# Convolution sums of VectorE held in PSUM and split into halves, in an RG-LRU and expert layer

## The chip, the cores and the metric

The kernel runs on one core of one Trainium2 chip. The metric is the time of one execution on the device in microseconds; of the kernel before, three runs gave a median of 131.0 us (130.85 to 131.06). Beside them stands one execution that the hardware profiler recorded.

## The reference

The input is x, 16 sequences of 256 tokens with 128 features, all fp32. The result is x plus two branches that both start from a layer norm of x:

```python
xn = layernorm(x)
# branch 1: a gated linear recurrence
xc  = causal depthwise conv(xn, 4 taps) + conv_b     # per feature, along a sequence, zeros in front
r   = sigmoid(xc @ W_r.T + b_r)
i   = sigmoid(xc @ W_i.T + b_i)
a   = sigmoid(log_a) ** (8 r)
h_t = a_t * h_(t-1) + sqrt(1 - a_t^2) * (i_t * xc_t)  # along each sequence
o   = h @ W_out.T ;  attn = o * rsqrt(mean(o^2) + 1e-6) * gamma
# branch 2: a mixture of 8 experts, each token goes to the best one
p   = softmax(xn @ Wr) ; e = argmax(p)                # at most 512 tokens per expert, in order
ffn = p[e] * (relu(xn @ W1[e]) @ W2[e])               # zero for tokens past an expert's 512
out = x + attn + ffn
```

The change is in the convolution. Token l of a sequence gets conv_b plus four products: its own value with the last tap, and those of tokens l-1, l-2 and l-3 with the taps before. The first one, two or three tokens of each sequence lack the products that would reach in front of it.

## The kernel before, in words

The 4096 tokens are cut into 8 halves of 512 tokens (HT), two to a chunk of 1024 (TC); a half holds two sequences. The convolution and the recurrence work on buffers with the 128 features on the partitions and the tokens along the free dimension: xnT (the normalised input), xc (the convolved one), dec, inp and sca (gates and scales). All these lie in SBUF, 16 KB a partition each. PSUM has eight banks of 512 fp32 columns.

Each engine has its own program, written out in order; semaphores join them.

- After the layer norm and the routing, POOL issues indirect DMAs, one for each 128 rows: gathers of an expert's tokens into xn_tok (L384, four for an expert) and scatters of its results into y_rows (L391). The order is: gathers for experts 0 to 3, then the scatters of expert 0, the gathers of expert 4, the scatters of expert 1, and so on (L398 to L405). A scatter waits for y_done, which the copy of the expert's result from PSUM into SBUF raises (evict, L977).
- PE convolves halves 0 and 1 as matmuls with diagonal matrices (conv, L463). Then, for expert e, `turn` transposes the gathered tokens into xg_bank, `up` multiplies them with W1 in three passes (L545 to L547: the weights and the tokens are each split into a rounded part and a rest), and `down` multiplies with W2 (L558). `up(e)` waits for the rest of the tokens (xg_lo_done) and of the weights (w_lo_done). In between stand the gates of a chunk (L492, `gates`) and the projections with W_out (L574), by the plans PE_AT and PE_AFTER (L283 to L285): gates of chunk 1 after expert 0's `down`, of chunk 2 after expert 1's, of chunk 3 after expert 2's.
- ACT copies, rounds (lead, columns), applies tanh, exp, square and relu, in the order of ACT_AT and ACT_AFTER.
- DVE does the routing, and then the convolution of halves 2 to 7, in chunks (convolve, L925, called by taps_of_chunk, L1001). Its order there (L1005 to L1016) is: the taps of chunk 1; weights_rest(1), L910; columns_rest(0), L943, which waits for ACT's rounded tokens of expert 0; the taps of chunks 2 and 3; then, for each expert, columns_rest of the next expert, the stages of DVE_AT (for expert 0: gated0, L960, and clip0, L949), evict (L980), and the stages of DVE_LATE. PE's `up(1)` needs columns_rest(1), and POOL's first scatter needs evict(0), so both come behind the taps of chunk 3 in DVE's order.

In `convolve`, the own token's product and the bias go into xc by one tensor_scalar over the 1024 columns (L932); each of the other three taps is a scalar_tensor_tensor (L936) that adds to xc the product of xnT shifted by one, two or three tokens, over all but the first tokens of the four sequences (1020, 1016 and 1012 columns). Each of them waits for the one before by conv_dve. `convolved` (L265) is what PE's gates and DVE's gated wait on before they read xc. `driven` is PSUM bank 7; DVE's recurrence `recur` (L963) writes its driving term there, and before that the bank held logits and small sums of the routing.

Of the kernel before, what the change touches and what calls it, by code (L numbers as in the profile page):

```python
# [9 lines left out]
ALU = mybir.AluOpType  # L10
# [4 lines left out]
B, L, D = 16, 256, 128  # L15
# [7 lines left out]
HT = T // NH  # L23
# [5 lines left out]
TAPS = 4  # L29
# [14 lines left out]
def rglru_moe_kernel(nc, x, params, gamma, weights, xn_rows, y_rows, out):  # L44
# [14 lines left out]
    with ExitStack() as ctx:  # L59
        def sb(name, shape, dt=F32):  # L60
            return ctx.enter_context(nc.sbuf_tensor(name, shape, dt))
# [4 lines left out]
        def sem(name):  # L66
            return ctx.enter_context(nc.semaphore(name))

        par = sb("par", [P, NPAR])
# [5 lines left out]
        xnT = sb("xnT", [P, T])  # L75
        xc = sb("xc", [P, T])
# [74 lines left out]
        driven = bank[7]  # L151
# [61 lines left out]
        conv_mm = sem("conv_mm")  # L213
        conv_act = sem("conv_act")
        conv_dve = sem("conv_dve")
        gate_mm = sem("gate_mm")
        gate_free = sem("gate_free")
        decay_done = sem("decay_done")
# [35 lines left out]
        PE_CONV = 2  # L254
# [10 lines left out]
        def convolved(eng, n):  # L265

            if n < PE_CONV:
                eng.wait_ge(conv_act, n + 1)
            else:
                eng.wait_ge(conv_dve, TAPS * (n // 2))  # L270


        LOW_STARTS = (0, 10, 20, 28)
# [134 lines left out]
        def _(pe):  # L408
# [75 lines left out]
            def gate_half(c, i):  # L484
                n = 4 * c + i
                convolved(pe, 2 * c + i % 2)
                if n >= 2:
                    pe.wait_ge(gate_free, n - 1)
                else:
                    pe.wait_ge(xnT_done, NH)  # L490
                w = WR_T if i < 2 else WI_T
                mm(gate[n % 2][:, :], par[:, w:w + D], xc[:, c * TC + (i % 2) * HT:c * TC + (i % 2 + 1) * HT],  # L492
                   start=True, stop=True).then_inc(gate_mm, 1)
# [278 lines left out]
        def _(dve):  # L772
            v = nc.vector
# [148 lines left out]

            taps = [0]

            def convolve(first, last):  # L925
                cols = slice(first * HT, last * HT)
                src = xnT[:, cols].rearrange("d (s l) -> d s l", l=L)
                dst = xc[:, cols].rearrange("d (s l) -> d s l", l=L)
                for back in range(TAPS):
                    k = CONV_W + TAPS - 1 - back  # L930
                    if back == 0:
                        ins = v.tensor_scalar(xc[:, cols], xnT[:, cols], par[:, k:k + 1],  # L932
                                              par[:, CONV_B:CONV_B + 1], ALU.mult, ALU.add)
                    else:
                        dve.wait_ge(conv_dve, taps[0])
                        ins = v.scalar_tensor_tensor(dst[:, :, back:], src[:, :, 0:L - back], par[:, k:k + 1],  # L936
                                                     dst[:, :, back:], ALU.mult, ALU.add)
                    ins.then_inc(conv_dve, 1)
                    taps[0] += 1

# [14 lines left out]
            def gated(c):  # L955
                dve.wait_ge(gate_free, 4 * c + 4)
                convolved(dve, 2 * c)
                convolved(dve, 2 * c + 1)
                for half in halves(c):
                    last = v.scalar_tensor_tensor(inp[:, half], inp[:, half], 1.0, xc[:, half], ALU.add, ALU.mult)  # L960
                last.then_inc(gated_done, 1)
# [37 lines left out]
                v.tensor_tensor(x_tok[:, cols], x_tok[:, cols], obank[n][:, :], ALU.add).then_inc(sum_done, 1)  # L999

            def taps_of_chunk(c):  # L1001
                convolve(2 * c, 2 * c + 2)

            names = {"gated": gated, "clip": clip, "recur": recur, "rows": rows, "rest": weights_rest}
            dve.wait_ge(xnT_done, NH)  # L1005
            taps_of_chunk(1)
            weights_rest(1)
            columns_rest(0)
            taps_of_chunk(2)
            taps_of_chunk(3)  # L1010
            for e in range(E):
                if e + 1 < E:
# [6 lines left out]
            for n in range(NH):  # L1019
                dve.wait_ge(y_in[n], 16)  # L1020
                dve.wait_ge(sum_done, n + 1)
                if n % 2 == 0:
                    for t in range(4 * n, 4 * n + 4):
                        cols = slice(t * D, (t + 1) * D)
                        last = v.scalar_tensor_tensor(ybuf[:, cols], ybuf[:, cols], prob[:, t:t + 1], x_tok[:, cols],
                                                      ALU.mult, ALU.add)
                else:
                    cols = slice(n * HT, (n + 1) * HT)
                    dve.wait_ge(weighed, 4 * (n // 2 + 1))
                    last = v.tensor_tensor(ybuf[:, cols], ybuf[:, cols], x_tok[:, cols], ALU.add)  # L1030
# [31 lines left out]
```

## Time and profile before

| | before |
|---|---|
| median of three runs | 131.0 us |
| the profiled execution | 130.56 us, of which span 128.7 us |
| busy: PE, DVE, ACT, POOL | 105.6, 95.9, 92.2, 82.5 us |
| L936, the three taps in xc | 9 instructions, 11.5 us busy, mean 1277 ns |
| L384 gathers; L391 scatters | 32 of 1063 ns; 32 of 988 ns |
| chain that ended last, by engine | PE 57%, DVE 8%, ACT 8%, DMA 8%, POOL 8%, issue 5% |

The span runs from the first instruction to the last; the execution's own time has 1.86 us around it. Busy times of different engines lie beside each other and do not add up to the span. The chain is followed back from the last instruction, at each step to what released it or to the instruction before it on its engine.

### The profile page before, as it was taken

The page shows a single profiled execution, that of the slowest core. Times are in us where ns is not written, and L with a number is a line of the kernel's source. Part 1 is how long each engine was busy: PE and PEld are TensorE (multiplying, and loading weights), DVE is VectorE, ACT ScalarE, POOL GpSimd, SP SyncE. Part 2 cuts the span into 40 slices and gives each one's busy share as a digit, 9 for nine tenths or more (in the row PEclk, how much of TensorE's full clock was granted, in tenths as well). Part 3 has the DMA queues.
Part 4 walks back from the last instruction along what each step waited for, and adds up shares of the span by engine and source line. Part 5 has one row for each costly group of instructions (what it writes and reads, how often), then busy time and mean ns, then how long its engine had stood idle before and what let it go on. Part 6 is the DMA issues. An engine that isn't in the chain of part 4 may idle for free.

```text
span 128.7 us, 2081 instructions
## 1 busy us (share of the span) xinstructions
PE 105.6 (82%) x676; PEld 86.2 (67%) x676; DVE 95.9 (75%) x215; ACT 92.2 (72%) x211; POOL 82.5 (64%) x107
## 2 busy tenths in 40 slices
PE   4998999999798999999999999999999997300000
PEld 4997997744366748938947989989699896300000
DVE  6388859989899990291098269999998959993980
ACT  2378699954587479969968999979973795913730
POOL 8966794048787887787887787878787877700000
PEclk9999999999999999999999999999999999955555
DMA  3994999922354373611621351212111111149997
GB/s 59 318 290 79 345 385 402 406 88 61 65 206 112 136 207 71 207 43 46 188 76 41 69 196 46 61 41 61 50 56 42 64 41 64 41 107 321 343 342 212
DMA packets 14363, 19.27 MB, mean 150 GB/s; under 512 B 1681, under 2 KB 10129, under 8 KB 14353
## 3 DMA queue, kind: packets, MB, share of 16 engines
q1 hardware_dynamic: 7968, 12.65, 30.2%
q0 software_dynamic: 2048, 4.20, 11.1%
q10 hardware_dynamic: 4336, 2.30, 6.8%
q8 instruction: 5, 0.08, 0.3%
q14 instruction: 6, 0.04, 0.1%
HBM read 10.76 MB, written 8.39 MB: 149 GB/s over the span
## 4 chain that ended last, share of the span: by engine, by line
PE 57%; DVE 8%; ACT 8%; DMA 8%; POOL 8%; issue 5%; POOLq 1%; SPq 1%; DVEq 0%; ACTq 0%
PE bank L558 17%; PE bank L492 9%; POOL xn_tok L384 6%; PE bank L545 5%; PE bank L547 4%; PE bank L546 4%; PE bank L424 4%; DMA dec<-y_rows 4%; ACT sq L722 3%; PE bank L574 3%; PE bank L412 3%; PE bank L532 3%; DMA xn_tok<-xn_rows,idx_in 2%; PE bank L436 2%; DMA y_rows<-xn_tok,idx_out 2%
## 5 line engine op out<-in xcount | busy, mean ns | idle before, releaser
L384 POOL DMA_INDIRECT xn_tok<-xn_rows,idx_in x32 | 34.0, 1063 | 15.8 <-issue 9.4
L391 POOL DMA_INDIRECT y_rows<-xn_tok,idx_out x32 | 31.6, 988 | 10.1 <-issue 9.7
L558 PE MATMUL bank<-w_raw,h_sb 128*128 128x128 f32 x256 | 29.9, 275 | 0.0
L558 PEld LDWEIGHTS bank<-w_raw,h_sb 128*128 128x128 f32 x256 | 29.2, 192 | 0.0
L708 ACT ACTIVATE h_sb<-bank 128x512 f32<-128x512 f32 x32 | 18.9, 597 | 4.8 <-PE bank L547 2.8
L492 PE MATMUL bank<-xc,par 128*128 128x512 f32 x32 | 15.5, 603 | 0.0
L545 PE MATMUL bank<-xg_hi,w_split 128*128 128x512 f32 x32 | 14.4, 449 | 0.3 <-ACT h_sb L708 0.3
L910 DVE TENSOR_TENSOR w_split<-w_raw,w_split 128x512 fp32r<-128x512 f32 x8 | 5.5, 684 | 11.7 <-ACT w_split L653 11.7
L547 PE MATMUL bank<-xg_hi,w_split 128*128 128x512 f32 x32 | 12.6, 393 | 0.0
L546 PE MATMUL bank<-xg_lo,w_split 128*128 128x512 f32 x32 | 12.5, 391 | 0.0
L936 DVE SCALAR_TENSOR_TENSOR xc<-xnT,par,xc 128x1020 f32<-128x1020 f32 (+2 forms) x9 | 11.5, 1277 | 0.3
L361 POOL TENSOR_SCALAR xn_tok<-x_tok,rstd,nmr 128x128 f32<-128x128 f32 x19 | 8.7, 473 | 3.4 <-DVE nmr L804 3.3
L973 DVE TENSOR_TENSOR_SCAN xnT<-dec,bank 128x256 f32<-128x256 f32 x16 | 10.1, 674 | 0.3
L722 ACT ACTIVATE sq<-bank 128x128 f32<-128x128 f32 x32 | 8.8, 274 | 2.0 <-PE bank L574 1.2
L492 PEld LDWEIGHTS bank<-xc,par 128*128 128x128 f32 x32 | 5.2, 189 | 7.2 <-issue 5.5
L574 PE MATMUL bank<-par,xnT 128*128 128x128 f32 x64 | 8.4, 276 | 1.2 <-DVE x_tok L999 1.2
L996 DVE SCALAR_TENSOR_TENSOR bank<-bank,rms,gam 128x128 f32<-128x128 f32 x32 | 9.1, 353 | 0.3
L574 PEld LDWEIGHTS bank<-par,xnT 128*128 128x128 f32 x64 | 7.9, 191 | 1.6 <-issue 1.4
L754 ACT ACTIVATE dec<-dec,prob 128x128 f32<-128x128 f32 x16 | 5.1, 389 | 5.3 <-DMA dec<-y_rows 5.2
L424 PE MATMUL bank<-w_router,dec 128*128 128x128 f32 x64 | 8.5, 278 | 0.5 <-ACT dec L622 0.5
L424 PEld LDWEIGHTS bank<-w_router,dec 128*128 128x128 f32 x64 | 7.8, 191 | 0.7 <-ACT dec L622 0.7
L675 ACT ACTIVATE dec<-bank,half_b 128x512 f32<-128x512 f32 x8 | 5.5, 687 | 3.7 <-PE bank L492 3.7
(117 smaller groups left out, 203.7 us busy)
## 6 DMA issues: line engine op xcount, KB each, us to landing
w_raw<-in_weights SPq DMA_DIRECT2D x8, 512.0 KB, 3.6
y_rows<-sca SPq DMA_DIRECT2D x4, 512.0 KB, 5.7
dec<-y_rows SPq DMA_DIRECT2D x8, 256.0 KB, 4.8
xn_rows<-xn_tok SPq DMA_DIRECT2D x3, 512.0 KB, 4.2
x_tok<-in_x SPq DMA_DIRECT2D x4, 256.0 KB, 6.2
x_tok<-in_x ACTq DMA_DIRECT2D x2, 512.0 KB, 8.0
out<-dec SPq DMA_DIRECT2D x4, 256.0 KB, 3.3
out<-dec ACTq DMA_DIRECT2D x4, 256.0 KB, 3.3
```

Of the source, the lines that this page charges most:

```text
L384: g.indirect_dma_start(gathered[:, s * D:(s + 1) * D], None, xn_rows, bass.IndirectOffsetOnAxis(ap=idx_in[:, s:s + 1], axis=0)).then_inc(g ...
L391: g.indirect_dma_start(y_rows, bass.IndirectOffsetOnAxis(ap=idx_out[:, s:s + 1], axis=0), gathered[:, s * D:(s + 1) * D], None).then_inc(s ...
L424: last = mm(LOGITS[group][:, o:o + D], xT[:, t * P:(t + 1) * P], w_router[:, :], start=True, stop=True)
L492: mm(gate[n % 2][:, :], par[:, w:w + D], xc[:, c * TC + (i % 2) * HT:c * TC + (i % 2 + 1) * HT], start=True, stop=True).then_inc(gate_mm, 1)
L545: mm(b, w_hi(e)[:, w], xg_hi[:, :], start=True, stop=False)
L546: mm(b, w_hi(e)[:, w], xg_lo[:, :], start=False, stop=False)
L547: mm(b, w_lo(e)[:, w], xg_hi[:, :], start=False, stop=True).then_inc(h_mm, 1)
L558: last = mm(tile_of(e, s), h_sb[:, k * CAP + s * P:k * CAP + (s + 1) * P], w_raw[:, e, F + k * D:F + (k + 1) * D], start=(k == 0), stop=(k ...
L574: last = mm(obank[n][:, i * D:(i + 1) * D], hs[:, t * P:(t + 1) * P], par[:, WO_T:WO_T + D], start=True, stop=True)
L708: a(h_sb[:, k * CAP:(k + 1) * CAP], hbank[n % 3][:, :], ACT.Relu).then_inc(h_done, 1)
L722: a(sq[:, :], obank[n][:, i * D:(i + 1) * D], ACT.Square, accum_out=ssq[:, t:t + 1]).then_inc(ssq_done, 1)
L936: ins = v.scalar_tensor_tensor(dst[:, :, back:], src[:, :, 0:L - back], par[:, k:k + 1], dst[:, :, back:], ALU.mult, ALU.add)
```

## The change

VectorE's convolution works on a half at a time instead of a chunk, and keeps the sum in `driven`, bank 7 of PSUM. The tensor_scalar of 512 columns writes there, and the taps of one and two tokens back read and write there. The last tap reads its sum from PSUM and writes xc in SBUF, over all but the first three tokens of the two sequences. Those 2 x 3 tokens, which the last tap leaves out, are copied from PSUM to xc by a small tensor_copy ahead of it, on a new semaphore edges_done. From the second half on, the tensor_scalar waits for the half before, as both use the bank. `convolved` counts halves in place of chunks, and the copies too. A chunk takes ten instructions in place of four.

```diff
--- before.py
+++ after.py
@@ -213,6 +213,7 @@
         conv_mm = sem("conv_mm")
         conv_act = sem("conv_act")
         conv_dve = sem("conv_dve")
+        edges_done = sem("edges_done")
         gate_mm = sem("gate_mm")
         gate_free = sem("gate_free")
         decay_done = sem("decay_done")
@@ -267,7 +268,8 @@
             if n < PE_CONV:
                 eng.wait_ge(conv_act, n + 1)
             else:
-                eng.wait_ge(conv_dve, TAPS * (n // 2))
+                eng.wait_ge(conv_dve, TAPS * (n - PE_CONV + 1))
+                eng.wait_ge(edges_done, n - PE_CONV + 1)
 
 
         LOW_STARTS = (0, 10, 20, 28)
@@ -922,19 +924,33 @@
 
             taps = [0]
 
-            def convolve(first, last):
-                cols = slice(first * HT, last * HT)
-                src = xnT[:, cols].rearrange("d (s l) -> d s l", l=L)
-                dst = xc[:, cols].rearrange("d (s l) -> d s l", l=L)
+            def convolve(n):
+
+
+                cols = slice(n * HT, (n + 1) * HT)
+
+                def by_sequence(buf):
+                    return buf.rearrange("d (s l) -> d s l", l=L)
+
+                src, acc, dst = by_sequence(xnT[:, cols]), by_sequence(driven[:, :]), by_sequence(xc[:, cols])
                 for back in range(TAPS):
                     k = CONV_W + TAPS - 1 - back
                     if back == 0:
-                        ins = v.tensor_scalar(xc[:, cols], xnT[:, cols], par[:, k:k + 1],
+                        if n > PE_CONV:
+                            dve.wait_ge(conv_dve, taps[0])
+                            dve.wait_ge(edges_done, n - PE_CONV)
+                        ins = v.tensor_scalar(driven[:, :], xnT[:, cols], par[:, k:k + 1],
                                               par[:, CONV_B:CONV_B + 1], ALU.mult, ALU.add)
+                    elif back < TAPS - 1:
+                        dve.wait_ge(conv_dve, taps[0])
+                        ins = v.scalar_tensor_tensor(acc[:, :, back:], src[:, :, 0:L - back], par[:, k:k + 1],
+                                                     acc[:, :, back:], ALU.mult, ALU.add)
                     else:
+
                         dve.wait_ge(conv_dve, taps[0])
+                        v.tensor_copy(dst[:, :, 0:back], acc[:, :, 0:back]).then_inc(edges_done, 1)
                         ins = v.scalar_tensor_tensor(dst[:, :, back:], src[:, :, 0:L - back], par[:, k:k + 1],
-                                                     dst[:, :, back:], ALU.mult, ALU.add)
+                                                     acc[:, :, back:], ALU.mult, ALU.add)
                     ins.then_inc(conv_dve, 1)
                     taps[0] += 1
 
@@ -999,7 +1015,8 @@
                 v.tensor_tensor(x_tok[:, cols], x_tok[:, cols], obank[n][:, :], ALU.add).then_inc(sum_done, 1)
 
             def taps_of_chunk(c):
-                convolve(2 * c, 2 * c + 2)
+                convolve(2 * c)
+                convolve(2 * c + 1)
 
             names = {"gated": gated, "clip": clip, "recur": recur, "rows": rows, "rest": weights_rest}
             dve.wait_ge(xnT_done, NH)
```

## Rows read from the trace of the kernel before

**Rows 1.** The chain of waits in order of time: start us, us, what

```profile
47.52 0.23 PE bank L545
...
106.93 0.61 DVE xn_tok L985 x3
107.60 0.96 POOL y_rows L391
```

**Rows 2.** Timeline of POOL: start us, us, engine, line, operation, count [idle before, releaser]

```profile
27.20 1.16 POOL L384 DMA_INDIRECT xn_tok<-xn_rows,idx_in  x1 [6.35 <-DVE idx_out L893]
...
41.73 1.71 POOL L384 DMA_INDIRECT xn_tok<-xn_rows,idx_in  x1 [0.31 <-issue]
...
47.62 1.02 POOL L384 DMA_INDIRECT xn_tok<-xn_rows,idx_in  x1 [0.30 <-issue]
49.24 0.99 POOL L391 DMA_INDIRECT y_rows<-xn_tok,idx_out  x1 [0.60 <-issue]
```

**Rows 3.** Timeline of DVE, 22 to 53 us

```profile
26.11 0.19 DVE L892 TENSOR_SCALAR idx_in<-bank 128x32 int32<-128x32 f32 x1 [0.41 <-PE bank L518]
26.22 0.18 DVE L893 TENSOR_TENSOR idx_out<-bank,dump 128x32 int32<-128x32 f32 x1
...
29.18 0.96 DVE L932 TENSOR_SCALAR xc<-xnT,par 128x1024 f32<-128x1024 f32 x1
30.17 3.90 DVE L936 SCALAR_TENSOR_TENSOR xc<-xnT,par,xc 128x1020 f32<-128x1020 f32 x3
33.99 0.69 DVE L910 TENSOR_TENSOR w_split<-w_raw,w_split 128x512 fp32r<-128x512 f32 x1
35.22 0.69 DVE L943 TENSOR_TENSOR xg_lo<-bank,xg_hi 128x512 fp32r<-128x512 f32 x1 [0.54 <-ACT xg_hi L702]
35.83 0.83 DVE L932 TENSOR_SCALAR xc<-xnT,par 128x1024 f32<-128x1024 f32 x1
...
40.50 0.81 DVE L932 TENSOR_SCALAR xc<-xnT,par 128x1024 f32<-128x1024 f32 x1
41.35 3.90 DVE L936 SCALAR_TENSOR_TENSOR xc<-xnT,par,xc 128x1020 f32<-128x1020 f32 x3
45.16 0.69 DVE L943 TENSOR_TENSOR xg_lo<-bank,xg_hi 128x512 fp32r<-128x512 f32 x1
...
47.75 0.67 DVE L980 COPY xn_tok<-bank 128x512 f32<-128x512 f32 x1
51.94 0.69 DVE L910 TENSOR_TENSOR w_split<-w_raw,w_split 128x512 fp32r<-128x512 f32 x1 [3.52 <-ACT w_split L653]
```

**Rows 4.** Timeline of PE and its weight loads (PEld), 22 to 50 us

```profile
35.96 0.54 PE L545 MATMUL bank<-xg_hi,w_split 128*128 128x512 f32 x1
...
39.60 0.65 PE L532 MATMUL bank<-ident,xn_tok 128*128 128x128 f32 x4 [0.56 <-DMA xn_tok<-xn_rows,idx_in]
...
46.95 0.79 PE L545 MATMUL bank<-xg_hi,w_split 128*128 128x512 f32 x1
...
46.92 0.19 PEld L545 LDWEIGHTS bank<-xg_hi,w_split 128*128 128x128 f32 x1 [0.24 <-issue]
```

**Rows 5.** Groups by line and form: names, shapes, count | busy us, mean ns | idle

```profile
L996 DVE SCALAR_TENSOR_TENSOR bank<-bank,rms,gam 128x128 f32<-128x128 f32 x32 | 9.1, 353 | 0.3
...
L969 DVE TENSOR_TENSOR bank<-inp,sca 128x512 f32<-128x512 f32 x8 | 5.5, 693 | 0.1
...
L960 DVE SCALAR_TENSOR_TENSOR inp<-inp,xc 128x512 f32<-128x512 f32 x8 | 5.2, 691 | 0.1
...
L1025 DVE SCALAR_TENSOR_TENSOR dec<-dec,prob,x_tok 128x128 f32<-128x128 f32 x16 | 4.5, 348 | 0.9 <-DMA dec<-y_rows 0.9
...
L985 DVE COPY xn_tok<-bank 128x128 f32<-128x128 f32 x4 | 0.9, 283 | 0.0
```

**Rows 6.** Windows: us, busy us of PE, PEld, DVE, ACT, POOL, granted clock, DMA

```profile
32.00:34.00 2.00, 1.18 (x4) 0.36 (x4) 1.96 (x3) 1.37 (x2) 1.39 (x3) 1.00 0.12 33
```

**Rows 7.** Line L384: duration ns min/median/max, first and last start us

```profile
L384 POOL DMA_INDIRECT xn_tok<-xn_rows,idx_in x32: 943/1005/1714, 27.2 to 90.5; - x32
```

## The prediction

> **What bounds the kernel now.** I read the chain of waits first, then VectorE's (DVE's) timeline from 22 to 53 us, because all of the change lies in the stretch where DVE convolves, then the durations by line and form, and last the rows of TensorE (PE) and GpSimd (POOL) just behind that stretch.
>
> The chain [rows 1] runs through PE at 47.52, in the second expert's first matmul, and comes out at the end in two DVE and POOL rows: the last experts' copies at 106.93, and a scatter at 107.60. From there four scatters, the read-back and the last sums follow. So two engines must be watched: PE, which is on the chain through the experts, and POOL, whose queue of indirect DMAs the chain joins at the end. POOL is as full as PE: its rows follow each other with 0.30 us between them [rows 2], 64 of them from 27.20 on, and the one at 107.60 starts after the same 0.30 us as its neighbours. What makes POOL late behind 49.24 is therefore not caught up again, unless its rows get shorter.
>
> DVE [rows 3] convolves halves 2 to 7 in three chunks of 1024 columns: one tensor_scalar (0.96, 0.83, 0.81 us) and three scalar_tensor_tensor (3.90 us together). A chunk costs 4.81 us from 29.18 to 33.99 and 4.67 from 35.83 to 40.50. It goes without idle time from 29.18 to 48.42 but for 0.54 us at 35.22, where it waits for ACT. Behind the last chunk stand the subtraction for expert 1 (45.16 to 45.85), gated0, clip0 and the copy of expert 0's result (47.75 to 48.42). The first lets PE begin expert 1, the last lets POOL begin expert 0's scatters. Behind them DVE has 3.52 us of idle time before 51.94, so only these two consumers can feel the convolutions.
>
> Their slack is small. PE's weight load for expert 1 comes at 46.92 after an issue gap [rows 4], 1.07 us behind the subtraction's end. POOL's first scatter comes at 49.24 [rows 2]; the gather ahead of it ends at 48.64, the copy at 48.42.
>
> **The change, part by part.** Three chunks of four instructions become six halves of five: a tensor_scalar of 512 columns from SBUF to PSUM, two scalar_tensor_tensor on PSUM, a copy of six columns from PSUM, and a scalar_tensor_tensor from PSUM to SBUF. Work per column is the same, so what is paid is fixed cost: 12 instructions of about 1000 columns go, 24 of about 512 and 6 tiny ones come.
>
> The scalar_tensor_tensor: 512 columns in SBUF take 691 ns [rows 5], and the old form 1.28 us for about 1020 (a third of 3.90, less the wait). On PSUM there is no row of 512. At 128 columns, L996 with input and output in PSUM takes 353 ns, L1025 all in SBUF 348; at 512, L969 writes PSUM in 693. So the place costs nothing that these rows show. Bounds: 0.64 us (half of 1.28) and 0.83: from L996 and L969 a column costs 0.885 ns ((693 - 353) / 384), so the old form has 0.38 us that do not go with its columns, and with 508 columns that makes 0.83 if all of it comes back. I take 0.70, near L960, which has the length, the operation and two such operands.
>
> The tensor_scalar: the old one does 1024 columns in 0.83, which is under half the time per column of a 512-column copy with PSUM on one side (L980 at 47.75 in [rows 3], 0.67 us). Bounds: 0.42 (half of 0.83) and 0.69 (L969, which writes PSUM). I take 0.68, between these two rows that have PSUM in them.
>
> The copy of six columns: bounds 0.11, by which the small L893 follows the small L892 (26.11 to 26.22 in [rows 3]), and 0.32, that of the 128-column copy L985 (0.283) and a wait. I take 0.11, start to start, since the last tap does not wait for the copy and six columns are nearer to L892's 32 than to 128.
>
> A wait for DVE's own result costs 0.035 a time (0.96 and 3.90 us end at 0.03 and 0.07 more than their instructions). In a half there are three. The wait added ahead of the next half's tensor_scalar, because the PSUM bank is used again, is one more and replaces an overlap of 0.08; behind it in the queue are only the next half and what follows it. The waits for the small copies on PE and in gated0 cost nothing: halves 2 and 3 are done by 35.1, PE wants them at 43.8. Bank 7 last held logits, which DVE itself has read by then, and its next user is DVE's first recurrence, in DVE's own order, so no one is kept from it.
>
> A half: 0.68 + 3 x 0.70 + 3 x 0.035 + 0.11 = 2.995 us (bounds 2.56 and 3.61). The first chunk: 2 x 2.995 + 0.035 - 0.08 = 5.945, so it ends at 35.13 in place of 33.99. The weights' subtraction (0.61) and expert 0's (0.61) follow at once, since ACT's input was there by 35.22: chunk 2 starts at 36.35, 0.52 late. PE's expert 0 is as late, which its 0.56 us of waiting for a gather at 39.60 [rows 4] just takes in. Chunks 2 and 3: 4 x 2.995 + 3 x 0.035 - 0.08 = 12.005, so the subtraction for expert 1 starts at 48.35 in place of 45.16: 3.19 late (bounds 0.92 and 6.85).
>
> On PE: the subtraction ends at 49.04, the first matmul starts 0.05 later, as the one at 35.96 did behind the subtraction of 35.22, and takes 0.54, as there: done at 49.63. Before it was done at 47.74 (46.95 + 0.79). PE is 1.89 us late from there on. The pause of some 1.5 us does not change the clock: between 32 and 34 PE was busy 1.18 of 2.00 us, and the granted clock stayed at 1.00 [rows 6], the 2.4 GHz level.
>
> On POOL: the copy ends at 51.61. The scatter starts between 0.30 (the usual gap) and 0.90 later (the gather at 27.20, which had waited for DVE's idx_in of 26.11 to 26.30). I take 0.40, near the gap of all later rows: 52.01, against 49.24, so 2.77 late. That exceeds PE's 1.89, the two met at 107.60, and I know of nothing that shortens POOL's queue in between: the end moves by 2.77 us (0.40 to 6.9 with the ends of all bounds).
>
> The profiled execution took 130.56 us (span 128.7 and 1.86 around it): 133.33 after. The median of the runs shown is 0.44 above it, and so is the forecast: 133.8 us.
>
> The Trainium skill has a rule that speaks harder against this change. Its page Perfetto Trace Analysis (Optimizing Scalar/DVE Operations) puts the access overhead of a DVE instruction at about 60 ns on SBUF and 125 on PSUM. The rows differ: 353 against 348 ns for L996 and L1025. By the page's 65 ns, four instructions a half and six halves would add 1.56 us, an estimate that makes 135.3.
>
> **The rivals.** First: PSUM is dearer than the rows of 128 columns show, since no row has a chain in which each instruction reads the PSUM columns that the last one wrote. With 0.75 for each tap and 0.15 for the copy, a half costs 3.185 us, the subtraction comes 1.14 us later still, and the time is 134.9. L969, after whose PSUM result the scan starts within 0.03 us, speaks against it.
>
> Second: POOL catches up. Of its gathers [rows 7] the median is 1005 ns and the longest 1714. One at 41.73 takes 1.71 while DVE runs the taps of chunk 3, on two SBUF operands, from 41.35 on. If fewer of the later ones meet such instructions in their new places, POOL gains back up to the 0.88 us by which PE is the less late, and then PE's path sets the end: 1.89 us, 132.9. It can also lose as much (134.7), as the meetings are a matter of phase.
>
> Third, on the other side: the conflict between the two engines is the price of the old form. DVE's second operand now comes from PSUM, the gathers no longer wait, and the taps don't either. Place: 27.2 to 48.6, where 16 gathers take 21.44 us; at the shortest, 0.943 + 0.30, they take 19.9. POOL is then free at 47.1, and scatter 0 starts 0.30 behind the copy, at 48.72 in place of 49.24: 0.52 gained, 130.5. It needs DVE to be no later than now, so a half of 2.33 us; up to 2.46 there is no loss. With 0.42 for the tensor_scalar a tap would have to take under 0.61 us, less than half the old one with half the columns. The row of 1.71 speaks for the conflict, L960's 691 ns against so short a tap. The Trainium skill says on this: an instruction of DVE with at most one SBUF input, outside the two-port modes, does not contend with GpSimd (SBUF — State Buffer, Who interferes with whom). I expect the shorter gathers, but idle time after them.
>
> **How the numbers follow.** The forecast, POOL late by about 2.77: 66%. Dearer PSUM (134.9 and above): 12%. PE's path alone, or a half of 2.7 to 2.8 us (132.3 to 132.9): 15%. The ends of all bounds together, a change within 0.2% (0.26 us, about what a measurement of this kernel can tell from none): 4%. The third rival: 3%. The range of 132.5 to 135.0 holds the forecast with the phase of POOL's rows to both sides, PE's path, and most of the dearer PSUM. Faster by over 0.2% 3%, within 4%, slower 93%.
>
> **What would show it.** In the profile after: the new tensor_scalar at 0.68 and the taps at 0.70 us, halves about 3.0 apart; the subtraction for expert 1 at about 48.3; a wait of PE for it of about 1.5 us; POOL idle for 4 us or so before its first scatter, released by DVE's copy; PE's granted clock at 1.00 through 49 us; gathers before 49 us all near 0.95. Wrong it would be if the taps on PSUM were under 0.61, if the first scatter came before 50 us, or if POOL's rows behind it shrank by more than 1 us in sum.

## The result and the profile after

The changed kernel took 135.41 us (median of ten runs, 134.85 to 136.15), the kernel before, on the same chip, 131.12 (130.85 to 131.66). The ratio is 1.033, with a 95% interval of 1.030 to 1.036: slower by 4.3 us. The forecast was slower by 2.8, to 133.8 us, and the time lies 0.4 above the range's upper end of 135.0. The direction was right; the size was not.

The page of the profile after (span; busy us, share and count by engine; the chain's shares; two groups by line: busy us, mean ns, idle):

```profile
span 133.6 us, 2107 instructions
...
PE 106.4 (80%) x676; PEld 86.7 (65%) x676; DVE 100.3 (75%) x233; ACT 92.3 (69%) x211; POOL 81.1 (61%) x107
...
PE 53%; DVE 23%; ACT 6%; DMA 5%; issue 4%; POOL 3%; POOLq 1%; SPq 1%; DVEq 0%; ACTq 0%
...
L386 POOL DMA_INDIRECT xn_tok<-xn_rows,idx_in x32 | 32.3, 1008 | 15.9 <-issue 9.4
L393 POOL DMA_INDIRECT y_rows<-xn_tok,idx_out x32 | 32.0, 1000 | 16.0 <-issue 8.8
```

DVE's share of the chain has grown from 8% to 23%: the convolutions are on the chain now. DVE's timeline after, the first half of chunk 1, the two subtractions, and the end of the last half:

```profile
29.13 0.80 DVE L942 TENSOR_SCALAR bank<-xnT,par 128x512 f32<-128x512 f32 x1
29.97 1.54 DVE L946 SCALAR_TENSOR_TENSOR bank<-xnT,par,bank 128x510 f32<-128x510 f32 x2
31.55 0.17 DVE L951 COPY xc<-bank 128x6 f32<-128x6 f32 x1
31.63 0.73 DVE L952 SCALAR_TENSOR_TENSOR xc<-xnT,par,bank 128x506 f32<-128x506 f32 x1
32.39 0.81 DVE L942 TENSOR_SCALAR bank<-xnT,par 128x512 f32<-128x512 f32 x1
...
36.15 0.68 DVE L959 TENSOR_TENSOR xg_lo<-bank,xg_hi 128x512 fp32r<-128x512 f32 x1
...
49.06 0.73 DVE L952 SCALAR_TENSOR_TENSOR xc<-xnT,par,bank 128x506 f32<-128x506 f32 x1
49.71 0.69 DVE L959 TENSOR_TENSOR xg_lo<-bank,xg_hi 128x512 fp32r<-128x512 f32 x1
...
52.12 0.69 DVE L996 COPY xn_tok<-bank 128x512 f32<-128x512 f32 x1
```

A half takes 3.26 us from start to start (29.13 to 32.39), where 3.03 were forecast (2.995 and the wait of 0.035 ahead of the next). Expert 1's subtraction starts at 49.71, 4.55 us later than in [rows 3], and the copy of expert 0's result ends at 52.81 in place of 48.42. What follows on PE and on POOL:

```profile
36.88 0.50 PE L547 MATMUL bank<-xg_hi,w_split 128*128 128x512 f32 x1 [0.78 <-DVE xg_lo L959]
...
39.74 0.60 PE L534 MATMUL bank<-ident,xn_tok 128*128 128x128 f32 x4
...
50.46 0.50 PE L547 MATMUL bank<-xg_hi,w_split 128*128 128x512 f32 x1 [2.86 <-DVE xg_lo L959]
```

```profile
43.61 0.94 POOL L386 DMA_INDIRECT xn_tok<-xn_rows,idx_in  x1 [0.30 <-issue]
...
46.10 0.94 POOL L386 DMA_INDIRECT xn_tok<-xn_rows,idx_in  x1 [0.30 <-issue]
53.62 0.99 POOL L393 DMA_INDIRECT y_rows<-xn_tok,idx_out  x1 [6.58 <-DVE xn_tok L996]
...
115.91 0.96 POOL L393 DMA_INDIRECT y_rows<-xn_tok,idx_out  x1 [0.30 <-issue]
```

Against [rows 4], PE's expert 0 is 0.9 us late, and its wait for a gather takes that in (39.74 against 39.60). Expert 1's first matmul ends 3.22 us later (50.96 against 47.74). Against [rows 2], POOL's first scatter comes 4.38 us later; the last one comes at 115.91, 4.52 later than in the timeline of before:

```profile
111.39 0.95 POOL L391 DMA_INDIRECT y_rows<-xn_tok,idx_out  x1 [0.30 <-issue]
```

The 48 scatters and gathers from the one to the other take as long as before: 62.29 us from first to last start, against 62.15. The span grew by 4.9 us; the last 0.4 of that lies in the read-back behind the last scatter.

### The profile page after: what moved, and what is told of

It reads as the page before. It is cut to its first block, busy times and chain, and to the rows that moved or that the text cites. A ratio compares the mean times of both kernels' runs of the same rounds, so it can differ in the third digit from the quotient of the medians.

```text
span 133.6 us, 2107 instructions
## 1 busy us (share of the span) xinstructions
PE 106.4 (80%) x676; PEld 86.7 (65%) x676; DVE 100.3 (75%) x233; ACT 92.3 (69%) x211; POOL 81.1 (61%) x107
## 4 chain that ended last, share of the span: by engine, by line
PE 53%; DVE 23%; ACT 6%; DMA 5%; issue 4%; POOL 3%; POOLq 1%; SPq 1%; DVEq 0%; ACTq 0%
PE bank L560 13%; DVE bank L946 7%; PE bank L426 6%; PE bank L494 5%; PE bank L547 5%; PE bank L549 4%; PE bank L548 4%; DMA dec<-y_rows 4%; DVE bank L942 4%; ACT sq L724 3%; PE bank L438 3%; PE bank L576 3%; PE bank L414 3%; DVE xc L952 2%; POOL y_rows L393 2%
## 5 line engine op out<-in xcount | busy, mean ns | idle before, releaser
L386 POOL DMA_INDIRECT xn_tok<-xn_rows,idx_in x32 | 32.3, 1008 | 15.9 <-issue 9.4
L547 PEld LDWEIGHTS bank<-xg_hi,w_split 128*128 128x128 f32 x32 | 6.0, 188 | 7.5 <-DVE xg_lo L959 5.8
L946 DVE SCALAR_TENSOR_TENSOR bank<-xnT,par,bank 128x510 f32<-128x510 f32 (+1 forms) x12 | 9.0, 753 | 0.4
L426 PEld LDWEIGHTS bank<-w_router,dec 128*128 128x128 f32 x64 | 8.3, 202 | 0.2 <-ACT dec L624 0.2
```

Source lines behind the costliest of these rows:

```text
L386: g.indirect_dma_start(gathered[:, s * D:(s + 1) * D], None, xn_rows, bass.IndirectOffsetOnAxis(ap=idx_in[:, s:s + 1], axis=0)).then_inc(g ...
L426: last = mm(LOGITS[group][:, o:o + D], xT[:, t * P:(t + 1) * P], w_router[:, :], start=True, stop=True)
L547: mm(b, w_hi(e)[:, w], xg_hi[:, :], start=True, stop=False)
L946: ins = v.scalar_tensor_tensor(acc[:, :, back:], src[:, :, 0:L - back], par[:, k:k + 1], acc[:, :, back:], ALU.mult, ALU.add)
```

## The experiments

**What makes an instruction dear: the place of the sum, or the operands.** The first two runs ask why the taps took 0.75 us and the tensor_scalar 0.81.

The split alone, sum in SBUF (the edit is shown against the changed kernel, and cut; the copy of six columns and the wait ahead of the next half are left out as well):

```diff
-                        ins = v.tensor_scalar(driven[:, :], xnT[:, cols], par[:, k:k + 1],
+                        ins = v.tensor_scalar(xc[:, cols], xnT[:, cols], par[:, k:k + 1],
...
-                        ins = v.scalar_tensor_tensor(acc[:, :, back:], src[:, :, 0:L - back], par[:, k:k + 1],
-                                                     acc[:, :, back:], ALU.mult, ALU.add)
+                        ins = v.scalar_tensor_tensor(dst[:, :, back:], src[:, :, 0:L - back], par[:, k:k + 1],
+                                                     dst[:, :, back:], ALU.mult, ALU.add)
```

> The split into halves alone: same 512-column instructions and waits on DVE's own results, but the sum stays in SBUF (xc), no copy of six columns and no wait between halves. Scalar theory (each operand that is one value per partition, as par[:, k], costs a DVE instruction some 60 ns wherever the sum lies; the rows of before: tensor_scalar L949 with constants 685 ns at its shortest, L932 with two such operands 807): taps 0.75 us as in the changed kernel, tensor_scalar about 0.54, a half about 2.8, expert 1's subtraction at about 47.3, time about 133.2. Place theory (PSUM adds some 60 ns to each access): taps 0.69, tensor_scalar 0.42 to 0.54, a half about 2.6, subtraction at about 46.0, time about 131.8. Both: gathers before 49 us stretched again where they begin inside a tap, as there are two SBUF operands.

Measured: 133.47 us, ratio 1.020 (1.015 to 1.026). Its groups by line and form, and three rows of POOL's timeline:

```profile
L943 DVE SCALAR_TENSOR_TENSOR xc<-xnT,par,xc 128x510 f32<-128x510 f32 x6 | 4.5, 750 | 0.2
...
L938 DVE TENSOR_SCALAR xc<-xnT,par 128x512 f32<-128x512 f32 x6 | 3.4, 567 | 0.0
```

```profile
43.25 1.26 POOL L385 DMA_INDIRECT xn_tok<-xn_rows,idx_in  x1 [0.30 <-issue]
44.81 0.94 POOL L385 DMA_INDIRECT xn_tok<-xn_rows,idx_in  x1 [0.30 <-issue]
...
51.10 0.99 POOL L392 DMA_INDIRECT y_rows<-xn_tok,idx_out  x1 [2.54 <-DVE xn_tok L987]
```

The taps take 750 ns in SBUF. The same groups of the changed kernel:

```profile
L942 DVE TENSOR_SCALAR bank<-xnT,par 128x512 f32<-128x512 f32 x6 | 4.9, 811 | 0.1
...
L946 DVE SCALAR_TENSOR_TENSOR bank<-xnT,par,bank 128x510 f32<-128x510 f32 x6 | 4.5, 754 | 0.2
...
L952 DVE SCALAR_TENSOR_TENSOR xc<-xnT,par,bank 128x506 f32<-128x506 f32 x6 | 4.4, 732 | 0.0
...
L951 DVE COPY xc<-bank 128x6 f32<-128x6 f32 x6 | 1.0, 165 | 0.2
```

So PSUM costs a tap nothing (754 against 750), and the last tap, which writes SBUF, takes 732. The tensor_scalar is another matter: 0.54 or 0.55 us in five of six instances in SBUF (mean 567), 811 in PSUM.

The changed kernel with constants in place of the weights and the bias, which changes the values of halves 2 to 7:

```diff
-                        ins = v.tensor_scalar(driven[:, :], xnT[:, cols], par[:, k:k + 1],
-                                              par[:, CONV_B:CONV_B + 1], ALU.mult, ALU.add)
+                        ins = v.tensor_scalar(driven[:, :], xnT[:, cols], 0.02,
+                                              0.01, ALU.mult, ALU.add)
...
-                        ins = v.scalar_tensor_tensor(acc[:, :, back:], src[:, :, 0:L - back], par[:, k:k + 1],
+                        ins = v.scalar_tensor_tensor(acc[:, :, back:], src[:, :, 0:L - back], 0.02,
```

> The changed kernel with constants (0.02 and 0.01) in place of the weights and bias of DVE's taps, so the convolution of halves 2 to 7 has other values; all else is as in the changed kernel. Scalar theory: taps on PSUM 0.69 us, tensor_scalar 0.69 (it drops by two operands, 0.12), a half about 2.95, subtraction at about 47.8, time about 133.5. Place theory: nothing changes, taps 0.75, tensor_scalar 0.81, time 135.4.

Measured: 133.65 us, ratio 1.019 (1.015 to 1.023). Groups by line and form:

```profile
L946 DVE SCALAR_TENSOR_TENSOR bank<-xnT,bank 128x510 f32<-128x510 f32 x6 | 4.2, 695 | 0.2
...
L942 DVE TENSOR_SCALAR bank<-xnT 128x512 f32<-128x512 f32 x6 | 4.1, 692 | 0.1
```

A tap loses 59 ns with its one operand per partition, the tensor_scalar 119 with its two. Both values are those of the scalar theory; the place theory had no change here.

The same constants in the kernel before:

> The kernel before (whole chunks, sum in SBUF) with constants in place of the weights and bias of DVE's taps, so those columns have other values. Scalar theory: tensor_scalar 0.69 in place of 0.81, taps 1.22 in place of 1.28, DVE's copy for expert 0 about 0.8 us earlier. Place theory: unchanged 0.81 and 1.28. Time by both 130.7 to 131.1, since POOL has its gathers until 48.6 and PE its own work until 46.9.

Measured: 131.41 us, ratio 1.004 (1.001 to 1.008). Groups by line and form:

```profile
L936 DVE SCALAR_TENSOR_TENSOR xc<-xnT,xc 128x1020 f32<-128x1020 f32 x3 | 3.7, 1221 | 0.1
...
L932 DVE TENSOR_SCALAR xc<-xnT 128x1024 f32<-128x1024 f32 x3 | 2.2, 730 | 0.0
```

The same 60 ns come off the long taps (1280 before). DVE's copy came 0.29 us earlier (it ends at 48.13) and not 0.8, as DVE waited 1.80 us for ACT at 35.41. POOL's first scatter gained as much, and its 48 rows from there on came out 0.78 shorter in sum (47.99 us against 48.77), but ahead of the last four POOL waited 1.35 us for DVE's copies in place of 0.30. So the last scatter starts where that of before does (111.34 against 111.39). The time did not fall, and is 0.4% above that of before; in the profiles that difference lies in the read-back, and I have no cause for it.

**Which lateness sets the end: POOL's or PE's.** In the changed kernel both are late. Its own trace gives a first answer. PE's path ends in DVE's four copies of expert 7's result, and the first of the four scatters that need them comes much later:

```profile
110.10 0.88 DVE L1001 COPY xn_tok<-bank 128x128 f32<-128x128 f32 x4
```

```profile
112.13 0.96 POOL L393 DMA_INDIRECT y_rows<-xn_tok,idx_out  x1 [0.30 <-issue]
```

The first copy ends at 110.38, 1.75 us ahead of that scatter, which follows the row before it after the usual 0.30. So PE's path has time to spare there, and POOL's queue has none. (The profile's chain passes from POOL's row at 110.86 to these copies, and so to PE; but that row is a scatter of expert 6, which does not need them.) Three runs test this.

The copy of expert 0's result ahead of the last half:

```diff
-            taps_of_chunk(3)
+            convolve(6)
+            evict(0)
+            convolve(7)
...
-                evict(e)
+                if e:
+                    evict(e)
```

> The changed kernel with the copy of expert 0's result moved ahead of the last half's taps: POOL's first scatter can start at about 47.8 us in place of 53.6, while expert 1's subtraction comes 0.6 us later still (50.3). Queue theory (POOL's queue of indirect DMAs, held up 4.4 us at the first scatter, sets the end): the end falls back on PE's path, about 3.8 us later than before, 134.7 to 135.0, so 0.4 to 0.7 faster than the changed kernel. PE theory (PE's lateness behind the subtraction sets the end): 0.6 slower, 136.0.

Measured: 135.86 us, ratio 1.036 (1.032 to 1.040). Neither theory had what happened. PE's timeline, and the busy time and granted clock by window (the columns as in [rows 6]):

```profile
51.03 0.50 PE L547 MATMUL bank<-xg_hi,w_split 128*128 128x512 f32 x1 [3.32 <-DVE xg_lo L959]
...
52.24 0.63 PE L548 MATMUL bank<-xg_lo,w_split 128*128 128x512 f32 x1
```

```profile
48.00:50.00 2.00, 0.00 (x0) 0.00 (x0) 1.93 (x4) 0.44 (x1) 1.65 (x2) 1.00 0.38 76
50.00:52.00 2.00, 0.97 (x4) 0.84 (x5) 2.00 (x4) 0.00 (x0) 1.39 (x3) 0.96 0.76 262
52.00:54.00 2.00, 2.00 (x7) 1.52 (x6) 0.78 (x2) 1.20 (x2) 1.70 (x2) 0.50 0.21 68
```

PE stood idle for 3.32 us, began expert 1, and then the granted clock fell to 0.50, the 1.2 GHz level; it was back at 1.00 from 56 us on. In that stretch a matmul followed the last after 0.43 us in place of 0.23, and PE lost another 1.5 us. POOL's first scatter did come early (48.05), but ahead of its last four POOL waited 1.36 us for DVE's copies behind PE, so this kernel ends on PE's path, 2.1 us later there than the changed kernel's. The run does not tell the theories apart.

Expert 1's subtraction ahead of chunk 3's taps:

```diff
+            columns_rest(1)
             taps_of_chunk(3)
...
-                if e + 1 < E:
+                if 0 < e and e + 1 < E:
                     columns_rest(e + 1)
```

> The changed kernel with expert 1's subtraction moved ahead of chunk 3's taps: PE begins expert 1 at 46.95 as in the kernel before, while POOL's first scatter stays at 53.6 us; PE then waits for the copy ahead of expert 1's second product, about 2.2 us. Queue theory: no change, 135.4. PE theory: 1.0 us faster, 134.4.

Measured: 135.23 us, ratio 1.031 (1.027 to 1.035), no change, as the queue theory had it. But PE was not on time: it waited 1.95 us at 52.84 for the copy, and behind that its clock too fell (0.55 between 54 and 56 us). So PE reached its later work 0.8 us later than in the changed kernel. Its copies of expert 7's result begin at 110.90 in place of 110.10, still ahead of the first scatter that needs them (111.65). That this cost nothing, with POOL's first scatter at 53.61 as in the changed kernel (53.62), speaks for the queue; a clean proof it is not.

POOL alone late, in the kernel before:

```diff
             pool.wait_ge(zero_out, 16 * C)
+            pool.wait_ge(w_hi_done, 3)
             for e in range(E):
```

> The kernel before with one wait added on POOL alone, ahead of its first scatter: for ACT's rounding of expert 2's weights (51.90 us there), so that the first scatter comes at about 52.7 in place of 49.24, 3.5 late; PE, DVE and ACT have no new wait. Queue theory (POOL's queue never catches up): the time rises by 3.3 to 3.6 us, to about 134.5. PE theory (the changed kernel's loss is PE's lateness): no change, 131.1.

Measured: 134.52 us, ratio 1.027 (1.022 to 1.032). POOL's timeline:

```profile
52.54 0.99 POOL L391 DMA_INDIRECT y_rows<-xn_tok,idx_out  x1 [3.93 <-ACT w_split L654]
...
109.82 0.96 POOL L391 DMA_INDIRECT y_rows<-xn_tok,idx_out  x1 [0.30 <-DVE xn_tok L986]
...
114.88 0.96 POOL L391 DMA_INDIRECT y_rows<-xn_tok,idx_out  x1 [0.30 <-issue]
```

The first scatter is 3.30 us late, the last 3.49, and the time rises by 3.47, with PE on time (its expert 1 begins at 46.72). POOL's lateness alone carries through. From first to last scatter the five kernels at hand need 62.15 (before), 62.29 (changed), 62.27 (split in SBUF), 62.23 (constants in PSUM) and 62.34 us (this one): the queue neither gains nor loses. The run with expert 1's subtraction moved took 61.83, also without a wait of POOL, so its rows can come out shorter by half a microsecond in sum.

**Where the loss can be avoided.** DVE has idle time behind the copy [rows 3]. Chunk 3's taps are wanted only by PE's gates behind expert 2:

```diff
             taps_of_chunk(2)
-            taps_of_chunk(3)
...
                 evict(e)
+                if e == 0:
+                    taps_of_chunk(3)
```

> The changed kernel with the taps of chunk 3 moved behind the copy of expert 0's result, into DVE's idle time; expert 1's subtraction then comes at 43.3 us and the copy at about 46. Queue theory: POOL's first scatter at 47.2 to 47.7, PE on time, so the end is PE's path as before: 131.0 to 131.5, 4 us below the changed kernel. Rival (the instructions themselves cost elsewhere, through their use of PSUM or of DVE): over 132.

> The kernel before with the same move of chunk 3's taps. Wake theory (before, POOL's first scatter at 49.24 came 0.82 us behind DVE's copy, which ended at 48.42, so it was DVE and not POOL's own issue that set it): with the copy at about 45.5 the first scatter follows the last gather by 0.3 to 0.6 us, at 48.9 to 49.2, and the time is 130.7 to 131.1, as PE's path stays. If POOL's own issue set it, the row stays at 49.24 with 0.60 of idle time.

Measured: 131.13 us, ratio 1.001 (0.998 to 1.004), with the sum in PSUM; 131.08 us, ratio 1.000 (0.997 to 1.003), for the kernel before. POOL's rows, in PSUM and then in SBUF:

```profile
47.16 0.99 POOL L393 DMA_INDIRECT y_rows<-xn_tok,idx_out  x1 [0.30 <-issue]
...
107.25 0.96 POOL L393 DMA_INDIRECT y_rows<-xn_tok,idx_out  x1 [1.36 <-DVE xn_tok L1001]
```

```profile
48.72 1.05 POOL L391 DMA_INDIRECT y_rows<-xn_tok,idx_out  x1 [0.30 <-issue]
```

The whole loss is gone. With the sum in PSUM the first scatter even comes 2.08 us earlier than in [rows 2], but POOL then waits for DVE's copies: 1.38 us ahead of expert 1's scatters (58.66), 0.66 ahead of expert 2's (69.17), and 1.36 ahead of the last four. And in the kernel before, where the copy now comes early, the 0.60 us of idle time ahead of the first scatter are 0.30: it had waited for DVE, as the wake theory said.

The wait at 107.25 is there because DVE takes up the norm of output half 3, which waits for ACT, ahead of the last copies:

```profile
104.71 0.18 DVE L1007 RECIPROCAL rms<-rms 128x4 f32<-128x4 f32 x1 [1.43 <-ACT rms L727]
```

Moving it behind them, on top of the move of chunk 3:

```diff
-                    6: "recur7 rows2 rows3",
-                    7: "rows4 rows5 rows6 rows7"}
+                    6: "recur7 rows2",
+                    7: "rows3 rows4 rows5 rows6 rows7"}
```

> The changed kernel with chunk 3's taps behind the copy of expert 0's result, and rows3 (the norm of output half 3) behind the last expert's copies, which then need not wait for ACT's rms of 104.5 us. In the run with chunk 3 moved alone, POOL waited 1.36 us ahead of its last four scatters (107.25). If that wait set the end there, they start at about 106.2 and the time is about 130.1, 1.0 below the kernel before; rival: the norms of halves 3 to 7, now 2 us later on DVE, take the place of the wait, 131.0 or more.

> The same two moves on the kernel before, sum in SBUF. With chunk 3 moved alone POOL went into its last four scatters with the usual 0.30 us, at 107.22, after a row that ended at 106.91: its queue is full there, as its first 16 gathers took until 48.4. If the conflict of the two-operand taps with POOL's gathers is what the queue lacks, nothing is gained here: 131.0 to 131.1. If the last copies alone count: 130.1, like the other.

Measured: with the sum in PSUM 129.72 us, ratio 0.991 (0.988 to 0.994); with the old taps 130.69 us, ratio 0.998 (0.995 to 1.001). The first scatter and two of the last four, in PSUM, and then the first and the last in SBUF:

```profile
47.32 0.99 POOL L393 DMA_INDIRECT y_rows<-xn_tok,idx_out  x1 [0.30 <-issue]
...
106.32 0.95 POOL L393 DMA_INDIRECT y_rows<-xn_tok,idx_out  x1 [0.30 <-DVE xn_tok L1001]
...
110.11 0.95 POOL L393 DMA_INDIRECT y_rows<-xn_tok,idx_out  x1 [0.30 <-issue]
```

```profile
48.81 1.05 POOL L391 DMA_INDIRECT y_rows<-xn_tok,idx_out  x1 [0.30 <-issue]
...
111.11 0.96 POOL L391 DMA_INDIRECT y_rows<-xn_tok,idx_out  x1 [0.31 <-issue]
```

The first is faster than both kernels, by 0.9% against the one before. The second lies between what its two theories gave (130.1, and 131.0 to 131.1). With the new taps the last scatter starts 1.00 us earlier than with the old ones in the same order. So once DVE's taps no longer stand in anyone's way, the new form of them is worth something. How it comes about is only in part shown. POOL's first 16 gathers pass undisturbed, and the first scatter comes 1.49 us earlier; but POOL waits again for the copies of experts 1 and 2 (1.38 and 0.66 us in place of 0.30 each) and loses 1.44 of that. What remains at the end is that its 48 rows from there on take 47.97 us in sum and with the old taps 48.92. Why they are shorter, and whether the place of the sum or the split does it, these runs do not show.

## Why the prediction fell short, point by point

- **The tensor_scalar: 0.68 forecast, 0.81 measured.** This is the first step that failed: what was measured lies outside the term's own bounds. The upper bound of 0.69 came from instructions without an operand per partition (L980, L969); this one has two, the weight and the bias, and each costs some 60 ns (692 with constants, 811 with both). The trace of before could have shown it: there, at 1024 columns in SBUF, L949 with constants takes 685 ns at its shortest, and L932 with two such operands 807. Six times 0.13 is 0.8 us. That PSUM would take away the fast form of this instruction was right: 0.54 in SBUF against 0.81. The Trainium skill says so too (VectorE: DVE Perf Modes, Why PSUM operands drop a tier): any operand in PSUM holds an fp32 instruction at 1x, the slowest mode. These two figures agree. One reading was wrong, though no number rested on it: 0.83 us for 1024 columns is not under half the time per column of the copy L980 (0.67 for 512), but about six tenths of it.
- **The taps: 0.70 forecast, 0.75, 0.75 and 0.73 measured.** The same cause. L960, the row I stood nearest to, has a constant in that place. The bounds, 0.64 and 0.83, did hold what was measured. Six times 0.14 is another 0.8 us. The comparison of places was right, since L996 and L1025 have such an operand both: PSUM is no dearer for a tap. The rival of a dearer PSUM had the right price for a tap, 0.75, for the wrong reason; that the time came out where it put it (134.9 and above) is luck. The 65 ns that the Trainium skill's page Perfetto Trace Analysis (Optimizing Scalar/DVE Operations) gives between the two places made 135.3, near the measured time, and that is luck too. For this instruction 754 ns in PSUM against 750 in SBUF, and 695 in PSUM with a constant against 691 for L960 in SBUF, show no such difference.
- **Waits and the small copy:** 0.035 a wait was right; the copy costs 0.08 from start to start where 0.11 was taken.
- **The chain on DVE:** the form of the sum was right: 0.8 and 0.8 us more by the two terms above, 0.2 less by the copies, and a start that was 0.05 earlier, make the 1.36 us between 48.35, forecast for expert 1's subtraction, and the measured 49.71.
- **POOL's release: 0.40 forecast, 0.81 measured.** This is the second step that failed. I read the 0.60 us ahead of the first scatter in [rows 2], labelled as issue, as POOL's own, and by that gave POOL 0.4 us of slack. In fact 49.24 is 0.82 behind the copy's end of 48.42, and the changed kernel shows the same 0.81 (52.81 to 53.62), the split in SBUF and the constants 0.82 each. So there was no slack, and DVE's lateness went over to POOL in full. That is 0.4 us.
- **POOL's queue sets the end, not PE:** right, as the last copies of the changed kernel and the run that made POOL alone late show. PE's lateness came out larger than forecast as well (3.22 against 1.89), from the same terms.
- **The clock:** it held in the changed kernel, at 1.00 from 46 to 52 us, as forecast from [rows 6]. The margin was thinner than that row suggested, as two experiments showed.
- **The rival on the other side** was half right. The gathers did become undisturbed, 0.94 each, and brought nothing here, as POOL then stood idle for 6.58 us.

The terms together: 1.36 us on DVE, less 0.16 as gated0 and clip0 ran faster (2.41 us from the subtraction's start to the copy's, 2.59 in [rows 3], and the copy itself 0.02 longer; POOL was idle beside them, but that this is the cause was not tried), and 0.41 at the release make the first scatter 1.61 us later than forecast, 4.38 against 2.77. The two medians differ by 4.29.

## What to carry to other kernels

A row is a price only for an instruction with the same operands: the length, the place and whether a factor is a constant or one value per partition all belong to it. Before slack is given to a queue of DMAs, subtract the end of what it waits for from its start, whatever the label says, and see whether that difference comes again elsewhere. Splitting work into more instructions on an engine that two others waited for paid here only once the order put those two first, and the order was worth more than the form of the taps.

## What the runs showed that I had not expected

- An operand with one value per partition costs a DVE instruction 59 to 61 ns, in either place: 754 against 695 (tap in PSUM), 1280 against 1221 (long tap in SBUF), 811 against 692 for two of them.
- Gathers that start while DVE runs a tap on two SBUF operands are often stretched: 1.25 or 1.26 us for four in the split with the sum in SBUF (43.25 is one), though 0.95 for one that started 0.02 into a tap (36.56). In the changed kernel, whose taps have one of the two in PSUM, all gathers from 29.88 to 46.10 take 0.94. What decides which are stretched is not shown.
- PE's granted clock fell to 0.50, the 1.2 GHz level, after PE had paused and begun to work again: the pause was 3.32 us in one run, 1.95 us in another. After 2.86 us in the changed kernel it did not. What decides it these runs don't settle.
- Where POOL's first scatter had to wait for DVE's copy, it started 0.81 or 0.82 us behind it; a later scatter that had to wait (107.25) started 0.28 behind its copy (106.69 to 106.97). Why the first is slower was not tried.
